# Recommender tower on one core: the last column tile's sums on TensorE, with three ScalarE banks there

## The edit

In the last column tile ScalarE has banks 0, 2 and 4 (12 products) and VectorE the other seven (27 products). GpSimd does nothing for that tile; TensorE adds the twelve products by matmuls with the identity into `misc`. VectorE's merge of the last chunk takes all four column tiles in its first step, three in its second, and the late one from `misc`; the fold is left out for the last tile, as TensorE transposes the four parts of `p2acc` into one PSUM tile by accumulating matmuls. The first MLP layer's prepared part comes after the identity matmuls and no longer waits for all five ring banks first.

```diff
+LAST = CTS - 1
+def a_banks(ct):
+    return A_BANKS if ct < LAST else A_BANKS[:3]
+def v_banks(ct):
+    return tuple(k for k in range(NB) if k not in a_banks(ct))
...
-            add_pair(CTS - 2)
-            add_last(CTS - 2)
-            add_first(CTS - 1)
-            add_quarters(CTS - 1)
-            add_inner(CTS - 1)
-            add_pair(CTS - 1)
-            add_last(CTS - 1)
+            add_pair(LAST - 2)
+            add_last(LAST - 2)
+            add_quarters(LAST - 1)
+            add_inner(LAST - 1)
+            add_pair(LAST - 1)
+            add_last(LAST - 1)
...
+            def merge_last():
+                c, before = CHUNKS - 1, 3 * (CHUNKS - 1)
+                dve.wait_ge(v_step, v_count(LAST, len(v_banks(LAST))))
+                dve.wait_ge(merge_step, before)
+                nc.vector.tensor_tensor(t_sum[:, :, :], acc[:, c % 2, 0, :, :], acc[:, c % 2, 1, :, :], ALU.add
+                                        ).then_inc(merge_step, 1)
+                dve.wait_ge(merge_step, before + 1)
+                dve.wait_ge(sum0, LAST)
+                nc.vector.tensor_tensor(t_sum[:, 0:DC - 1, :], t_sum[:, 0:DC - 1, :], a_sum[:, c % 2, 0:DC - 1, :], ALU.add
+                                        ).then_inc(merge_step, 1)
+                dve.wait_ge(sum_last, 1)
+                nc.vector.tensor_tensor(t_sum[:, DC - 1, :], t_sum[:, DC - 1, :], last_sum, ALU.add).then_inc(merge_step, 1)
+                dve.wait_ge(merge_step, before + 3)
+                nc.vector.scalar_tensor_tensor(p2acc[:, :, :], t_sum[:, :, :], 0.0, p2acc[:, :, :], ALU.max, ALU.add
+                                               ).then_inc(merge_step, 1)
...
-            for n in range(3):
-                merge(CHUNKS - 1, n, 0, DC - 1)
-            for n in range(3):
-                merge(CHUNKS - 1, n, DC - 1, DC, 3)
-            fold_p2(TILES - 1)
+            merge_last()
...
             def mlp_tail():
                 a = B - P
+                pe.wait_ge(mlp_act, 2 * MLP_STEPS)
+                banks = a_banks(LAST)
+                for i, k in enumerate(banks):
+                    pe.wait_ge(a_free, LAST * NA + i + 1)
+                    for n in range(MB):
+                        last = nc.tensor.matmul(last_sum, ident_f[:, :], prod[:, LAST % P_RING, i, n * S:(n + 1) * S],
+                                                start=(i == 0 and n == 0), stop=(i == len(banks) - 1 and n == MB - 1))
+                last.then_inc(sum_last, 1)
                 pe.wait_ge(p1_done, TILES)
-                pe.wait_ge(mlp_act, 2 * MLP_STEPS)
                 pe.wait_ge(l1_free, CHUNKS)
                 pe.wait_ge(f_made, NF * CHUNKS)
-                for n in range(CTS * NB, CTS * NB + RING):
-                    wait_bank_free(pe, n)
                 for o in range(4):
+                    if o >= 2:
+                        wait_bank_free(pe, CTS * NB + o - 2)
                     nc.tensor.matmul(tail1[o], wt1[0:NCTX, 2, o * P:(o + 1) * P], ctx_t[0:NCTX, a:], start=True, stop=False)
                     nc.tensor.matmul(tail1[o], wt1[:, 0, o * P:(o + 1) * P], p1[:, a:], start=False, stop=False)
-                pe.wait_ge(p2_done, TILES)
-                nc.tensor.transpose(tail_t, p2[:, 3, :], ident_f[:, :]).then_inc(tail_mm, 1)
+                for n in range(2, RING):
+                    wait_bank_free(pe, CTS * NB + n)
+                pe.wait_ge(merge_step, 3 * CHUNKS + 1)
+                for d in range(DC):
+                    last = nc.tensor.matmul(tail_t, p2acc[:, d, :], ident_f[:, :], start=(d == 0), stop=(d == DC - 1))
+                last.then_inc(tail_mm, 1)
```

More of the change, by code:

```diff
@@ L35, with v_count @@
 A_BANKS = (0, 2, 4, 6, 8)
[L36 to L39, removed]
+NA = len(A_BANKS)
+LAST = CTS - 1
[3 more added lines that the diff above has]
+    return tuple(k for k in range(NB) if k not in a_banks(ct))
+def v_count(ct, i=0):
+    whole = ct * sum(len(BANK_M[k]) for k in v_banks(0))
+    return whole + sum(len(BANK_M[k]) for k in v_banks(ct)[:i])
 GB = DC * NB
@@ L130, in build @@
         bank = ps("bank", [P, RING, CH])
-        tail1 = [e_rep[:, 0:P], l1_acc[:, 0:P], misc[:, 0:P], bank[:, 0, 0:P]]
-        tail_t, tail3 = bank[:, 1, 0:P], bank[:, 1, 0:P]
+        last_sum, tail_t = misc[:, 0:P], misc[:, 0:P]
+        tail1 = [e_rep[:, 0:P], l1_acc[:, 0:P], bank[:, 0, 0:P], bank[:, 1, 0:P]]
+        tail3 = bank[:, 4, 0:P]
         tail2 = [bank[:, 2, 0:P], bank[:, 3, 0:P]]
@@ L157, in build @@
         sum3, sum2, sum1, sum0 = sem("sum3"), sem("sum2"), sem("sum1"), sem("sum0")
-        sum_first = sem("sum_first")
+        sum_last = sem("sum_last")
         merge_step, p2_done = sem("merge_step"), sem("p2_done")
@@ L176, in wait_late @@
             eng.wait_ge(in_late[tile % E_SLOTS], 16 * (M - EARLY) * (tile // E_SLOTS + 1))
-        def v_steps(ct, i):
-            return ct * VM + V_BEFORE[i]
         def wait_bank_free(eng, n):
@@ L184, in wait_bank_free @@
                 return
-            if k in A_BANKS:
-                eng.wait_ge(a_free, ct * NA + A_BANKS.index(k) + 1)
+            if k in a_banks(ct):
+                eng.wait_ge(a_free, ct * NA + a_banks(ct).index(k) + 1)
             else:
-                eng.wait_ge(v_step, v_steps(ct, V_BANKS.index(k) + 1))
+                eng.wait_ge(v_step, v_count(ct, v_banks(ct).index(k) + 1))
         block = ctx.enter_context(nc.Block())
@@ L274, in gather @@
                     last = (tile - E_SLOTS + 1) * CPT * DC
-                    pool.wait_ge(v_step, v_steps(last, 0))
+                    pool.wait_ge(v_step, v_count(last))
                     pool.wait_ge(a_free, last * NA)
@@ L290, in add_by_transfer @@
                                     ).then_inc(in_sum[ct % 2], 16)
[L292 to L296, removed]
             def add_quarters(ct):
                 n = NA * S
[L300 to L303, removed]
+                pool.wait_ge(in_sum[ct % 2], 16 * (ct // 2 + 1))
                 wait(pool, sum0, ct - 1)
@@ L332, in _ @@
             begun = M
-            for ct in range(CTS):
+            for ct in range(LAST):
                 for n in range(begun, M + gathers_before(ct)):
@@ L336, in _ @@
                 begun = max(begun, M + gathers_before(ct))
-                if ct < CTS - 1:
-                    add_by_transfer(ct)
+                add_by_transfer(ct)
                 if ct:
@@ L387, in scale_bank @@
             def scale_bank(ct, i):
-                k, tile, d = A_BANKS[i], ct // (CPT * DC), ct % D
+                k, tile, d = a_banks(ct)[i], ct // (CPT * DC), ct % D
                 act.wait_ge(bank_ready, ct * NB + k + 1)
@@ L445, in _ @@
                                 mlp(BATCH_IN.index(c), step)
-                    if c >= 0 and g % NB in A_BANKS:
-                        scale_bank(c * DC + g // NB, A_BANKS.index(g % NB))
+                    ct, k = c * DC + g // NB, g % NB
+                    if c >= 0 and k in a_banks(ct):
+                        scale_bank(ct, a_banks(ct).index(k))
             mlp_tail()
@@ L489, in scale_add_bank @@
             def scale_add_bank(ct, i):
-                k, tile, d = V_BANKS[i], ct // (CPT * DC), ct % D
+                k, tile, d = v_banks(ct)[i], ct // (CPT * DC), ct % D
                 c, j = divmod(ct, DC)
@@ L497, in scale_add_bank @@
                 for n, m in enumerate(BANK_M[k]):
-                    step = V_BEFORE[i] + n
+                    step = v_count(ct, i) - v_count(ct) + n
                     src = bank[:, (ct * NB + k) % RING, n * S:(n + 1) * S]
@@ L502, in scale_add_bank @@
                     if step >= 2:
-                        dve.wait_ge(v_step, ct * VM + step - 1)
+                        dve.wait_ge(v_step, v_count(ct) + step - 1)
                     if step == 1:
@@ L508, in scale_add_bank, with merge @@
                                                        ALU.mult, ALU.add).then_inc(v_step, 1)
-            def merge(c, n, a=0, b=DC, first=0):
+            def merge(c, n):
                 tile, q = divmod(c, CPT)
-                step = 3 * c + first
-                wait(dve, merge_step, step + n)
+                wait(dve, merge_step, 3 * c + n)
                 if n == 0:
-                    dve.wait_ge(v_step, v_steps(4 * c + b, 0))
-                    nc.vector.tensor_tensor(t_sum[:, a:b, :], acc[:, c % 2, 0, a:b, :], acc[:, c % 2, 1, a:b, :], ALU.add
+                    dve.wait_ge(v_step, v_count(4 * (c + 1)))
+                    nc.vector.tensor_tensor(t_sum[:, :, :], acc[:, c % 2, 0, :, :], acc[:, c % 2, 1, :, :], ALU.add
                                             ).then_inc(merge_step, 1)
                 if n == 1:
-                    dve.wait_ge(sum0, 4 * c + b)
-                    nc.vector.tensor_tensor(t_sum[:, a:b, :], t_sum[:, a:b, :], a_sum[:, c % 2, a:b, :], ALU.add
+                    dve.wait_ge(sum0, 4 * (c + 1))
```

(22 more changed lines are left out.)

## The computation

```python
def _cin_layer(x0, xk, W, b):
    out = jnp.einsum('bhd,bmd,shm->bsd', xk, x0, W) + b[None, :, None]
    return jax.nn.relu(out)
x1 = _cin_layer(x0, x0, W1, b1)      # x0: [1024, 39, 16], W1: [128, 39, 39]
x2 = _cin_layer(x0, x1, W2, b2)      # W2: [128, 128, 39]
z = jnp.concatenate([x1.sum(axis=-1), x2.sum(axis=-1)], axis=-1)
...
h = jnp.concatenate([z, dense_ctx], axis=1)
h = jnp.maximum(h @ W_top1 + b_top1, 0.0)
h = jnp.maximum(h @ W_top2 + b_top2, 0.0)
y = h @ W_top3
```

## Where the time went without the edit

| What | Value |
|---|---|
| median of three runs | 1201.86 us |
| profiled execution, its own time | 1213.87 us |
| its span | 1212.1 us |
| TensorE (PE) busy | 1121.3 us, 93% |
| VectorE (DVE) busy | 947.1 us, 78% |
| GpSimd (POOL) busy | 847.6 us, 70% |
| ScalarE (ACT) busy | 798.4 us, 66% |
| chain that ended last | PE 45%, POOL 20%, issue 15%, DMA 11%, DVE 6% |

### Its profile

How to read it: one execution, slowest core, us unless ns; L and a number is a source line. 1 busy time by engine, 2 the same in 40 slices (tenths; PEclk the granted TensorE clock), 3 DMA queues, 4 the chain that set the end, 5 groups by cost and what they waited for, 6 DMA issues and landing times.

```text
span 1212.1 us, 17500 instructions
## 1 busy us (share of the span) xinstructions
PE 1121.3 (93%) x4468; PEld 827.8 (68%) x4468; DVE 947.1 (78%) x2846; ACT 798.4 (66%) x2718; POOL 847.6 (70%) x956
## 2 busy tenths in 40 slices
PE   0059999999999999999999999999999999999996
PEld 0037777777777777777776567777777777776684
DVE  2027889899898889888898468998888988875786
ACT  4016767777777777767776467777676777765683
POOL 7744887778678878778778456788777864542455
PEclk9999999999999999999999999999999999999998
DMA  5246568675876477665976238764686749662341
GB/s 168 46 122 134 109 128 181 132 150 98 182 163 127 94 149 176 140 124 109 194 137 142 45 70 181 170 130 92 135 178 125 146 97 202 146 135 44 71 93 33
DMA packets 73516, 154.47 MB, mean 127 GB/s; under 512 B 14339, under 2 KB 27525, under 8 KB 73414
## 3 DMA queue, kind: packets, MB, share of 16 engines
q0 software_dynamic: 28272, 85.81, 39.4%
q1 hardware_dynamic: 45142, 67.53, 20.7%
HBM read 66.26 MB, written 3.81 MB: 58 GB/s over the span
## 4 chain that ended last, share of the span: by engine, by line
PE 45%; POOL 20%; issue 15%; DMA 11%; DVE 6%; ACT 2%; another core or an unknown queue 1%; SPq 0%; POOLq 0%; DVEq 0%; ACTq 0%
PE bank L605 35%; DMA prod<-prod 10%; PE l_acc L589 8%; POOL tree L307 6%; POOL emb L278 5%; POOL tree L314 3%; POOL prod L289 3%; DVE acc L507 2%; POOL tree L319 2%; POOL a_sum L328 2%; PE misc L625 1%; DVE t_sum L516 1%; DMA prod<-w_by_h 1%; ACT prod L395 1%
## 5 line engine op out<-in xcount | busy, mean ns | idle before, releaser
L395 ACT ACTIVATE prod<-bank,emb 128x128 f32<-128x128 f32 x2560 | 721.9, 375 | 329.5 <-PE bank L605 297.4
L507 DVE SCALAR_TENSOR_TENSOR acc<-bank,emb,acc 128x128 f32<-128x128 f32 x2176 | 611.9, 342 | 149.1 <-PE bank L605 134.1
L605 PE MATMUL bank<-w2h,x1h 128*128 128x512 f32 (+1 forms) x1280 | 540.5, 422 | 13.5 <-DVE acc L507 9.7
L605 PE MATMUL bank<-w2l,x1h 128*128 128x512 f32 (+1 forms) x1280 | 495.6, 387 | 0.0
L605 PE MATMUL bank<-w2h,x1l 128*128 128x512 f32 (+1 forms) x1280 | 471.2, 430 | 2.7 <-issue 1.5
L278 POOL DMA_INDIRECT emb<-tbl,idx x312 | 309.7, 993 | 82.3 <-issue 75.9
L605 PEld LDWEIGHTS bank<-w2h,x1h 128*128 128x128 f32 x1280 | 241.4, 189 | 120.2 <-issue 59.8
L605 PEld LDWEIGHTS bank<-w2h,x1l 128*128 128x128 f32 x1280 | 241.1, 188 | 90.6 <-issue 37.0
L307 POOL TENSOR_TENSOR tree<-prod 128x640 f32<-128x640 f32 x128 | 240.9, 1882 | 86.1 <-DMA prod<-prod 86.0
L605 PEld LDWEIGHTS bank<-w2l,x1h 128*128 128x128 f32 x1280 | 241.4, 189 | 62.8 <-issue 23.3
L289 POOL DMA_DIRECT2D prod<-prod x127 | 124.8, 982 | 185.7 <-ACT prod L395 182.7
(11 more groups left out here) (79 smaller groups left out, 278.5 us busy)
## 6 DMA issues: line engine op xcount, KB each, us to landing
prod<-prod POOLq DMA_DIRECT2D x127, 640.0 KB
z<-e_rows SPq DMA_DIRECT2D x160, 234.0 KB
z<-e_rows SPq DMA_DIRECT2D x192, 78.0 KB
emb<-tbl,idx POOLq DMA_INDIRECT x312
z<-e_rows SPq DMA_DIRECT2D x32, 156.0 KB
prod<-w_by_h SPq DMA_DIRECT2D x3, 832.0 KB
e_rows<-e_t SPq DMA_DIRECT2D x8, 256.0 KB
wt<-w_top SPq DMA_DIRECT2D x2, 512.0 KB
```

The costliest lines, as they stand in the source:

```text
L395: last = nc.scalar.activation(prod[:, ct % P_RING, i, n * S:(n + 1) * S], bank[:, (ct * NB + k) % RING, n * S:(n + 1) * S], ACT.Copy, scal ...
L507: nc.vector.scalar_tensor_tensor(dst, src, scale, dst if step else b2_row[:, :], ALU.mult, ALU.add).then_inc(v_step, 1)
L605: last = nc.tensor.matmul(out_bank[:, 0:b - a], x, w[:, a:b], start=(n == 0), stop=(n == 2))
```

## Expected

The end was bound by GpSimd's sum, VectorE's merge and fold, then TensorE's transpose; afterwards by TensorE's matmuls. A 1.4 to 3.3 us gain there, plus 0.5 to 1 from the clock, accompanied the forecast 1198.5 us, 3.4 less, range 1196.0 to 1201.5.

## Measured

Change in run time: -0.57%.

The kernel after takes 1194.81 us (median of six runs, 1193.78 to 1197.34) against 1201.99: a ratio of 0.9943, interval 0.9929 to 0.9957, or 5.2 to 8.5 us less. The profiled execution took 1195.14 us, with a span of 1193.3 us.

The account below looks back on a forecast made before the run.

Parts of the forecast that it names:

- the sum that gave the end of the transposes: TensorE after its banks end at 1193.24: identity, prepared and transposing matmuls end at 1201.4 to 1203.3, gaining 1.4 to 3.3 us.
- VectorE: Last column tile: eight more products end 2.1 us later, at 1196.3; two whole merge steps about 0.7 us each; ready about 1199.
- The way to slower: GpSimd's adds for the tile before run beside VectorE's merges: transposes about 1206, time 1203.3; slower by over 0.3% chance 0.04.
- TensorE comes last: At the kernel's end VectorE is ready by about 1199, while TensorE's transposes end later, at 1201.4 to 1203.3.
- The price of a matmul: TensorE's tail: a 128-column matmul is two instructions, 0.42 or 0.30 us; twelve identity 3.6 to 5.0, eight prepared 3.4, four transposing 1.2 to 1.7.
- The clock: Behind the transposes: granted clock, 0.62 after the idle stretch, stays near 1 with TensorE kept busy, worth 0.5 to 1 us.
- The fold off the path: Last column tile: the change takes VectorE's fold of 1.0 us off the path to the end.

## Afterwards

### Why the prediction was right on the path and wrong on the sizes

The forecast was 1198.5 us in a range of 1196.0 to 1201.5; measured were 1194.81, a gain of 7.2 us where 3.4 were forecast. The step that failed is the price of TensorE's matmuls in the sum that gave the end of the transposes; smaller misses are the overlap of its terms and the clock. The main cause of the outcome is the one that the forecast named: the last column tile's sum left GpSimd, whose chain had kept TensorE idle for 6.55 us, and TensorE makes it in 2.84 us without a wait. With GpSimd adding the tile's twenty ScalarE products again, and the rest of the change kept, the tail behind TensorE's last bank matmul was 19.85 us, as against 18.86 before and 12.89 after.

- **VectorE: right.** Its products end about 2.1 us later, its merge steps cost 0.69, 0.56, 0.28 and 0.69 us because GpSimd is done before they start, and it is ready 5.25 us behind the last bank; forecast were about 5.8. The way to slower, merges of 1.6 to 3.2 us beside GpSimd's adds, didn't come about. It is real where the two overlap: with GpSimd's sums put back, the same 384-column add took 3.15 us, not 0.56. The Trainium skill, page GPSIMD Engine Reference, section Key points, says that GpSimd shares its SBUF interfaces with VectorE, with contention for VectorE instructions that have two SBUF inputs; these two durations agree.
- **TensorE comes last: right.** It starts the transposes 0.60 us after VectorE is ready, and eight more identity matmuls cost 1.79 us of TensorE's time, while VectorE's eight fewer products brought nothing. That is why three ScalarE banks and not five: with five the tail was 16.04 us, though about 1.4 us of it came with a lower clock in that execution.
- **The price of a matmul: wrong, and the largest miss.** Twelve identity matmuls were put at 3.6 to 5.0 us and took 2.84; four transposes at 1.2 to 1.7 and took 1.06. The eight prepared matmuls (the part of the first MLP layer that needs no p2), put at 3.4, took 3.40. In an unbroken series one instruction followed the other after 0.11 us, where the forecast had 0.15 and 0.21. The 0.21 came from matmuls with 16 and 128 rows in turn: grouped by rows the same eight took 2.24 us instead of 3.40. The 0.15 was a mean over a stretch with a granted clock of 0.62. Against the middle of the forecast this term gave 1.5 us and 0.4 us more. Another 0.4 us is overlap: the sum added the three durations end to end, while their rows add up to 7.30 us and lie within 6.91. With these, the gain ahead of the end of the transposes was 4.60 us where 1.4 to 3.3 were forecast.
- **The clock: right in direction, undersized, and not for the reason given.** The forecast read the clock of 0.62 as what the idle stretch left behind, expected it to stay near 1 with TensorE kept busy, and put that at 0.5 to 1 us; between the two profiled executions, what follows the transposes became 1.37 us shorter. With the idle stretch of the kernel before filled by 26 unused matmuls, the last layers ran at 1.00 and took 1.27 us less. But there the clock had been 0.54 over 3.50 us in which TensorE was busy throughout, and with five ScalarE banks it fell to 0.61 behind 3.20 us of unbroken work. So keeping TensorE busy does not by itself keep the clock up, and that it stayed at 1.00 in the profiled execution of the kernel after is in part luck. Over whole executions the mean clock rounds to 1.000 in four of that kernel's six, and in six of twelve with five banks.
- **The fold off the path: no gain that the runs show.** The forecast counted its 1.0 us as taken off the path, though its sum ended on TensorE and had no term for it. With the fold and a single transpose put back, the transpose ended 6.75 us behind the last bank, where the four matmuls of the kernel after ended at 6.91. The tail of that execution was 14.31 us, but the 1.4 us more lie in layers that ran at half clock; the ratios, 0.9947 of before and 0.9943, are too close to tell.

The tail accounts for 5.97 of the 7.2 us, and the interval of the time runs from 5.2 to 8.5. Whether the other 1.2 us exist is open. The run with GpSimd's sums put back was 0.2% faster than before (0.9967 to 0.9994) with a tail 1.0 us longer, which points to some gain ahead of the tail, but no row shows it.

### What to carry to other kernels

At the end of a kernel, a sum that a slow engine makes alone can be cheaper as accumulating matmuls with the identity on an engine that waits for it; then the engine that makes it sets how many terms it should get. Price a matmul from rows of its own shape, in an unbroken series and at the clock that it will have: a mean over mixed shapes or over a stretch at half clock overstated it here by 1.4 to 1.9 times. And count what follows an idle stretch with the stretch: with work in the stretch, the layers behind it took 1.3 us less.

### What the runs showed of the hardware that was not expected

Matmuls with 16 and with 128 rows in turn took 0.21 us per instruction, grouped by rows 0.14 (0.11 from one start to the next within a group), at the same granted clock of 1.00.

The granted clock also fell while TensorE was busy. With five ScalarE banks TensorE was busy for 4.40 of 4.40 us in the identity matmuls and for 3.20 of 3.20 us with the prepared matmuls in turn, and in the next 1.6 us the clock was 0.61. With GpSimd's sums put back the clock was 0.89 in 4.10 us without a break, ahead of the idle stretch. With the fold put back TensorE was busy for 3.40 of 3.40 us in the same matmuls, idle for 0.44, and the sixteen instructions of the second layer ran at 0.50 for 3.20 us. In the kernel after the clock stayed at 1.00 through the same matmuls. What made the difference wasn't settled; behind the transposes alone it is 0.85 to 1.6 us from one profiled execution to the other.
